# A vision block with a top-2 mixture of experts on one core: expert results scattered by an adding DMA instead of gathered at the end

## The chip, the cores and the metric

One core of a Trainium2 chip. The time is that of one execution on the device in microseconds; for the kernel before it is the median of 3 runs. The profile is one execution of its own.

## What is computed

32 images of 96x96 are cut into 36 patches each; with two class tokens that makes 38 tokens an image, 1216 in all, of width 256. One attention layer follows (16 heads of 64), then a mixture of 8 experts of which each token uses 2:

```python
h = tok(x); h = concatenate([cls_tok, h])            # 32 x 38 x 256
h = h + attention(layernorm(h))                      # causal, w_u, b_u
probs = softmax(layernorm(h) @ W_router)             # 8 experts
top_k_probs, top_k_idx = top_k(probs, 2)
top_k_probs = top_k_probs / (sum(top_k_probs) + 1e-8)
gate = silu(r @ W_gate[e] + b_gate[e]); up = r @ W_up[e] + b_up[e]
expert_out = (gate * up) @ W_out[e] + b_out[e]       # 256 -> 512 -> 256
h = h + sum over the two experts of weight * expert_out
```

## The kernel before

Everything is float32; each product is made of three (high part by high, high by low, low by high), so every weight and every activation is split into a high and a low part.

**Attention stage.** The tokens go in 4 groups of 8 images (304 tokens), each in three blocks of 114, 114 and 76 rows (`NS`). `turn_steps` writes out one order of steps, which every engine walks through with its own part of each step. Per group, after the projection the residual stream is in `H` (12 blocks of rows in SBUF), the normed rows are in `xn2`, and `choose` (parts 0 to 5, on VectorE) finds the two experts and their weights; `rank` on TensorE and `place` on VectorE find the row in its expert's region for each token. `scatter` on GpSimd writes the rows of `xn2` with 6 indirect DMAs a group into `Xs` in DRAM (8 regions). This is done in the next group's turn, and for the last group behind the loop.

**Between the stages.** VectorE makes the table `tab` (counts, first block and last block of each expert); each engine reads it into registers (`all_bounds`, 8 reads). Then VectorE works out, for each token, the position of its two results in `Ys` (`posy`, `posy_i`).

**Expert stage.** The experts go one after the other, each in blocks of 128 rows; here there are 23 blocks. For block j:
- SP reads the rows, `xs<-Xs` (L592); TensorE transposes them (`rows`), ScalarE and VectorE make `bTh`, `bTl`.
- TensorE: `gate_or_up` twice into banks 0 and 1, `rows` of the next block, `outputs` of the block before (bank 4), `hidden_transposes`.
- VectorE: `hidden` (adds the biases, multiplies into `hid`, L1447), `rows_lo`, `add_bo` (adds `b_out` to the results of the block before, into `ysb`, L1437), `hidden_lo`. `ysb` is one buffer.
- ScalarE: SiLU, the high parts, and `store_y`: `Ys<-ysb` (L849).

After the blocks of expert e, ScalarE converts the gate and up weights of expert e+2 (L827), VectorE its output weights, and GpSimd makes their low parts (`split_lo`, L659, three operations), and then issues the loads of expert e+4 into the freed `raw` buffer (L480). TensorE waits for `s_wlo` of an expert before its first block.

**The end.** When all blocks of experts 0 to 6 are stored, GpSimd gathers the rows of each token's lower-numbered expert from `Ys`, 12 indirect DMAs (L720), and when all are stored, those of the higher-numbered one, 12 more. VectorE adds weight times row to `H` (L1476), and SP stores each finished block of `H` (L600).

Of the kernel before, what the change touches and what calls it, by code (L numbers as in the profile page):

```python
# [5 lines left out]
F32 = mybir.dt.float32  # L6
# [37 lines left out]
CHOOSE, PLACE = 26, 9  # L44
# [6 lines left out]
MAXBLOCKS = (2 * TOKENS + EXPERTS * P) // P  # L51


def vit_tower(nc, x, cls_tok, tok_W, tok_b, tok_class, tok_pos, w_q, w_k, w_v, w_u, b_u,
# [13 lines left out]
    Xs = nc.dram_tensor("Xs", (EXPERTS * REGION, EMB), F32, kind="Internal").ap()  # L68
    Ys = nc.dram_tensor("Ys", ((MAXBLOCKS + 1) * P, EMB), F32, kind="Internal").ap()
    with ctx:  # L70
# [15 lines left out]
        zero = sb("zero", [P, EMB])  # L86
# [6 lines left out]
        yshift = sb("yshift", [P, EXPERTS])  # L93
# [4 lines left out]
        xn2 = sb("xn2", [P, NSUB, EMB])  # L98
# [4 lines left out]
        pw = sb("pw", [P, NSUB, EXPERTS])  # L103
# [12 lines left out]
        hot = sb("hot", [P, GROUPS + 1, 2, NSUB, EXPERTS])  # L116
        posf = sb("posf", [P, GROUPS + 1, 2, NSUB])
        wst = sb("wst", [P, GROUPS + 1, 2, NSUB])
        posy = sb("posy", [P, GROUPS, 2, NSUB])
        posy_i = sb("posy_i", [P, GROUPS, 2, NSUB], U32)  # L120
# [3 lines left out]
        sty = sb("sty", [P, EXPERTS])  # L124
# [52 lines left out]
        ysb = sb("ysb", [P, EMB])  # L177
        ty = sb("ty", [P, GROUPS, 2, NSUB, EXPERTS])
        st8 = sb("st8", [P, EXPERTS, EXPERTS])
        nbc = sb("nbc", [P, EXPERTS, MAXNB])  # L180
        gath = [r.rearrange("p (b e) -> p b e", e=EMB) for r in raw]
# [14 lines left out]
        s_ys0 = sem("s_ys0")  # L196
# [10 lines left out]
        s_yst = sem("s_yst")  # L207

        s_gath = [[sem(f"s_gath{k}_{i}") for i in range(n)] for k, n in enumerate((GROUPS, BLOCKS))]
        s_out = sem("s_out")  # L210
# [39 lines left out]
        s_posy = sem("s_posy")  # L250
# [18 lines left out]
        s_add = sem("s_add")  # L269
# [23 lines left out]
        def turn_steps(attention, following):  # L293
# [24 lines left out]
            for t in range(NQ + 7):  # L318
# [15 lines left out]
                if t < 4:  # L334
                    add("choose", t)
# [28 lines left out]
                if t in (6, 7):  # L364
                    add("choose", t - 2)
# [100 lines left out]
        outd = out.rearrange("b t e -> (b t) e")  # L466

# [31 lines left out]
        def clear_tails(eng, experts, done):  # L499
# [3 lines left out]
            for e in experts:  # L503
                count = eng.value_load(tab[0:1, 0, e:e + 1], min_val=0, max_val=TOKENS)
                eng.dma_start(Xs[bass.ds(count + e * REGION, P), :], zero[:]).then_inc(done, 16)
# [24 lines left out]
        def _(sp):  # L530
# [20 lines left out]
            for i in range(3):  # L551
# [11 lines left out]
            sp.dma_start(Ys.rearrange("(b p) e -> p b e", p=P),  # L563
                          zero[:].rearrange("p (b e) -> p b e", b=1).broadcast_to([P, MAXBLOCKS + 1, EMB])
                          ).then_inc(s_ys0, 16)
            with sp.Fori(1, GROUPS - 1) as g:
# [940 lines left out]
```

## Time and profile before

| what | us |
|---|---|
| median of 3 runs (lowest, highest) | 542.69 (539.94, 543.76) |
| the profiled execution, own time | 541.02 |
| its span, first to last instruction | 539.0 |
| TensorE busy (share of the span) | 429.8 (80%) |
| VectorE busy | 287.7 (53%) |
| ScalarE busy | 212.9 (40%) |
| GpSimd busy | 171.0 (32%) |
| first rows of the expert stage asked for | 372.9 |
| TensorE's last product | 506.4 |
| first and last gather issued | 496.5, 531.1 |

The profiled execution took 2.0 us more than its span, and 1.7 us less than the median. Times in the rows are us from the start of the span. PE is TensorE, PEld its weight loads, DVE VectorE, ACT ScalarE, POOL GpSimd; a q behind a name is the engine's sequencer. Idle time of an engine that nothing waits for costs nothing; so the chain of waits and the stretches are read before the busy times. Clock shares are of 2.4 GHz.

### The profile page before, as it was taken

The numbers are of one execution on the slowest core, as the hardware profiler recorded it, in microseconds if no ns is written. First come the engines' busy times: TensorE is split into PE (matmuls) and PEld (weight loads), VectorE is DVE, ScalarE is ACT, GpSimd is POOL, SyncE is SP. The second block draws the span as 40 slices with busy tenths as digits, with TensorE's granted clock in tenths as the row PEclk, the third lists the DMA queues.
The fourth block names the chain that finished last, engine by engine and source line by source line (L and its number), as shares of the span: only waits on it lengthen the run. The fifth ranks groups of instructions, "written<-read, shape, count | busy, mean of one in ns | idle before, by whom it ended". The sixth has DMA issues, their size and how long they took to land.

```text
span 539.0 us, 10355 instructions
## 1 busy us (share of the span) xinstructions
PE 429.8 (80%) x3128; PEld 376.7 (70%) x3128; DVE 287.7 (53%) x829; ACT 212.9 (40%) x519; POOL 171.0 (32%) x153
## 2 busy tenths in 40 slices
PE   0361799999999999999999998830999999899400
PEld 0361688889888998888898887830887887778400
DVE  1547216665246574166652466554477677677532
ACT  0251267534476433675343555510144344443100
POOL 3017000421004120004210053705245467542774
PEclk9995699999999999999999999775799999999955
DMA  7586001300003000001060012024736437431334
GB/s 122 181 276 220 2 1 25 91 2 2 0 0 93 19 0 0 0 0 47 12 221 1 1 44 84 2 78 134 273 88 206 166 92 258 138 97 50 95 96 116
DMA packets 29407, 44.92 MB, mean 83 GB/s; under 512 B 5971, under 2 KB 21094, under 8 KB 29254
## 3 DMA queue, kind: packets, MB, share of 16 engines
q1 hardware_dynamic: 15414, 22.31, 14.1%
q0 software_dynamic: 7776, 15.09, 9.3%
q10 hardware_dynamic: 6192, 7.21, 4.8%
q8 instruction: 12, 0.20, 0.1%
q14 instruction: 13, 0.11, 0.1%
HBM read 32.34 MB, written 12.22 MB: 83 GB/s over the span
## 4 chain that ended last, share of the span: by engine, by line
PE 57%; issue 12%; DVE 8%; DMA 8%; POOL 6%; SPq 5%; ACT 2%; ACTq 1%; POOLq 0%; DVEq 0%
PE bank L875 12%; PE bank L877 11%; PE bank L876 11%; PE bank L961 8%; POOL raws L720 5%; PE bank L985 5%; PE bank L972 3%; DMA PP<-in_L_attn_w_u_dram 3%; DMA xs<-Xs 3%; SPq L548 2%; DVE Wkl L1154 2%; PE bank L1114 2%; PE bank L956 2%; PE bank L884 1%; DVE hid L1447 1%
## 5 line engine op out<-in xcount | busy, mean ns | idle before, releaser
L642 POOL DMA_INDIRECT Xs<-xn,pos_i x30 | 33.9, 1130 | 142.3 <-DVE pos_i L1235 134.7
L1320 DVE TENSOR_REDUCE rowmax<-bank 114x4 f32<-114x456 f32 (+1 forms) x48 | 27.6, 576 | 55.0 <-PE bank L961 53.1
L788 ACT ACTIVATE PP<-bank,nmax 114x114 f32<-114x114 f32 (+1 forms) x192 | 50.0, 348 | 7.2 <-DVE nmax L1324 5.0
L961 PE MATMUL bank<-KT,QT 64*114 64x114 f32 (+1 forms) x384 | 45.8, 259 | 0.0
L961 PEld LDWEIGHTS bank<-KT,QT 64*114 64x114 f32 (+1 forms) x384 | 37.8, 165 | 10.7 <-issue 10.7
L985 PE MATMUL bank<-V,PP 114*114 114x65 f32 (+1 forms) x384 | 41.7, 253 | 0.0
L985 PEld LDWEIGHTS bank<-V,PP 114*114 114x114 f32 (+1 forms) x384 | 39.4, 173 | 0.0
L659 POOL TENSOR_TENSOR Wgl<-raws,Wgh 128x1024 fp32r<-128x1024 f32 x8 | 19.2, 2395 | 56.1 <-ACT Wgh L827 51.5
L720 POOL DMA_INDIRECT raws<-Ys,posy_i x24 | 29.0, 1209 | 16.4 <-issue 16.4
L776 ACT ACTIVATE V<-bank 114x512 f32<-114x512 f32 (+1 forms) x24 | 14.3, 597 | 48.4 <-PE bank L877 48.4
L798 ACT ACTIVATE PP<-bank 114x456 f32<-114x456 f32 (+1 forms) x48 | 24.1, 503 | 21.3 <-PE bank L972 20.8
L884 PE MATMUL bank<-ident,Xr 48*128 48x48 f32 x144 | 14.6, 244 | 22.0 <-DVE Xr L1247 22.0
L669 POOL TENSOR_TENSOR rstd<-veps,minus_half 114x1 f32<-114x1 f32 (+1 forms) x12 | 6.7, 555 | 76.8 <-DVE veps L1258 76.8
L875 PE MATMUL bank<-Woh,hTh 128*128 (+1 forms) x96 | 29.3, 305 | 1.5 <-DVE hTl L1451 1.5
L884 PEld LDWEIGHTS bank<-ident,Xr 48*128 48x128 f32 x144 | 12.6, 158 | 25.2 <-issue 24.9
L844 ACT ACTIVATE hTh<-bank 128x512 fp32r<-128x512 f32 x23 | 13.8, 599 | 39.0 <-PE bank L1114 39.0
L875 PE MATMUL bank<-Wuh,OTh 128*114 128x256 f32 (+1 forms) x96 | 27.9, 290 | 0.5 <-DVE OTl L1159 0.3
L875 PE MATMUL bank<-xTh,Wkh 128*128 128x304 f32 x64 | 20.8, 326 | 8.7 <-DVE Wkl L1154 8.7
L876 PE MATMUL bank<-Wul,OTh 128*114 128x256 f32 (+1 forms) x96 | 27.3, 284 | 0.0
L877 PE MATMUL bank<-Wuh,OTl 128*114 128x256 f32 (+1 forms) x96 | 27.3, 284 | 0.0
L840 ACT ACTIVATE gact<-gsum 128x512 f32<-128x512 f32 x23 | 14.4, 628 | 32.3 <-DVE gsum L1442 32.3
L876 PE MATMUL bank<-Wol,hTh 128*128 (+1 forms) x96 | 27.1, 283 | 0.0
(205 smaller groups left out, 1318.6 us busy)
## 6 DMA issues: line engine op xcount, KB each, us to landing
Ys<-zero SPq DMA_DIRECT2D x1, 3584.0 KB, 20.3
X<-in_x_dram SPq DMA_DIRECT2D x32, 108.0 KB
raws<-in_L_ffn_W_gate_dram POOLq DMA_DIRECT2D x6, 512.0 KB, 4.4
raws<-in_L_ffn_W_up_dram POOLq DMA_DIRECT2D x6, 512.0 KB, 5.1
raws<-in_L_ffn_W_out_dram POOLq DMA_DIRECT2D x6, 512.0 KB, 6.3
Ys<-ysb ACTq DMA_DIRECT2D x24, 128.0 KB, 1.7
xs<-Xs SPq DMA_DIRECT2D x23, 128.0 KB, 2.6
bgu<-in_L_ffn_b_gate_dram ACTq DMA_DIRECT2D x6, 256.0 KB, 3.9
```

Source lines behind the costliest of these rows:

```text
L642: pool.indirect_dma_start(out=Xs, out_offset=bass.IndirectOffsetOnAxis(ap=pos_i[0:NS[s], k, s:s + 1], axis=0), in_=xn2[0:NS[s], s, :], in_ ...
L659: pool.tensor_tensor(lo, raw[k][:, j * 1024:(j + 1) * 1024], hi.bitcast(F32), ALU.subtract).then_inc(s_wlo, 1)
L720: pool.indirect_dma_start(out=gath[k][0:n, b, :], out_offset=None, in_=Ys, in_offset=bass.IndirectOffsetOnAxis(ap=posy_i[0:n, b // NSUB, k ...
L788: ins = act.activation(Pr[0:n, r, h * n:(h + 1) * n], T.bank_of(("S", i))[0:n, h * n:(h + 1) * n], ACT.Exp, bias=nmax[0:n, r, h:h + 1], sc ...
L798: act.activation(PT[0:n, r, 0:4 * n], T.bank_of(use)[0:n, 0:4 * n], ACT.Copy).then_inc(s_tpact, 1)
L875: pe.matmul(dst, a_hi, b_hi, start=first, stop=False)
L876: pe.matmul(dst, a_hi, b_lo, start=False, stop=False)
L877: return pe.matmul(dst, a_lo, b_hi, start=False, stop=last)
L884: ins = pe.transpose(T.bank_of(("x", c))[:, w * XP:(w + 1) * XP], Xr[0:XP, c % 2, w, :], ident[0:XP, 0:XP])
L961: ins = pe.matmul(dst[0:n, h * n:(h + 1) * n], QT[r, half * 4 + h, t], KT[r, half * 4 + h, t], start=False, stop=(h == 3))
L985: ins = pe.matmul(T.bank_of(use)[0:n, h * (HD + 1):(h + 1) * (HD + 1)], PT[0:n, r, h * n:(h + 1) * n], V[0:n, s, (half * 4 + h) * 2 + par, :],
L1320: dve.tensor_reduce(rowmax[0:n, r, :], T.bank_of(use)[0:n, 0:4 * n].rearrange("p (h k) -> p h k", h=4), AX.X, ALU.max).then_inc(s_rm, 1)
```

## The change

- `Ys` and its clearing write are gone. `Acc` in DRAM has a row for each token and 128 spare ones. While the attention stage runs, SP stores the 12 blocks of `H` into it, and the rows of `pads` into the spare rows.
- A row of `Xs` now has 272 numbers: the 256 normed ones, the 8 router probabilities of the token divided by the sum of its top two, and the token's number. Spare rows carry a number of a spare row of `Acc`. `choose` has five parts; the last writes weights and numbers into `xn2`, now ahead of `place`.
- For each block SP reads the last 16 numbers of the rows into `iw` with a second DMA. VectorE multiplies `hid` and the output bias by the row's weight of the expert, so `ysb` holds weighted rows. `ysb` is a ring of four.
- GpSimd takes each block over: it copies the token numbers to `idx`, the rows to `res` and issues an indirect DMA that **adds** `res` onto the rows of `Acc`. Each waits for the landing of the one before. This is for the blocks of experts 0 to 6, in the order: the blocks of expert e, then the split (and load) of expert e+2 as before.
- After the last of these SP copies `Acc` to the output in one DMA. Then for each block of expert 7 GpSimd gathers the block's rows from `Acc`, adds `ysb`, and scatters the sum to the output (spare rows are out of bounds and left out).
- ScalarE's stores, VectorE's sums at the end, the 24 gathers and the 12 stores of `H` to the output are gone.

```diff
+            sp.wait_ge(s_dset, NDSET)
+            sp.dma_start(Acc[TOKENS:TOKENS + P, :], pads[:, 0:EMB]).then_inc(s_acc0, 16)
+            def store_rows(T, g, i):
+                mm_done(sp, T, g, ("proj", i))
+                sp.dma_start(Acc[bass.ds(g * GT + AT[i], NS[i]), :],
+                             H[0:NS[i], bass.ds(g * NSUB + i, 1), :].rearrange("p a e -> p (a e)")
+                             ).then_inc(s_acc0, 16)
...
-                    sp.dma_start(xs[:], Xs[bass.ds(row, P), :]).then_inc(s_xs, 16)
+                    sp.dma_start(xs[:], Xs[bass.ds(row, P), 0:EMB]).then_inc(s_xs, 16)
+                    sp.wait_ge(s_iw, j * 16 + 16)
+                    sp.dma_start(iw[:, bass.ds(j + 1, 1), :].rearrange("p a n -> p (a n)"),
+                                 Xs[bass.ds(row, P), EMB:ROW]).then_inc(s_iw, 16)
...
+            sp.wait_ge(s_sct, at[EXPERTS - 1] * 16 + 32)
+            sp.dma_start(outd.rearrange("(a r) e -> a (r e)", r=4),
+                         Acc[0:TOKENS, :].rearrange("(a r) e -> a (r e)", r=4)).then_inc(s_bulk, 16)
...
+            pool.wait_ge(s_tab, 1)
             pool.wait_ge(s_xs, 16)
             for k in range(2):
                 load_expert(pool, 2 + k, k, s_raw2)
-            for e in range(2, EXPERTS):
+            def split_expert(e):
...
+            def index_of(tile, j, done):
+                wait_first(pool, s_iw, j * 16 + 16)
+                pool.tensor_copy(tile[:], iw[:, bass.ds(j, 1), EXPERTS:EXPERTS + 1].rearrange("p a n -> p (a n)")
+                                 .bitcast(U32)).then_inc(done, 1)
+                wait_first(pool, done, j + 1)
+            def ring(j):
+                return ysb[:, bass.ds(j % NRING, 1), :].rearrange("p a n -> p (a n)")
+            def scatter_add(j):
+                wait_first(pool, s_sct, j * 16 + 16)
+                index_of(idx, j, s_idx)
+                pool.sem_inc(s_idxg, 1)
+                wait_first(pool, s_ysb, j + 1)
+                pool.tensor_copy(res[:], ring(j)).then_inc(s_res, 1)
+                wait_first(pool, s_res, j + NRING + 1)
+                pool.indirect_dma_start(out=Acc, out_offset=bass.IndirectOffsetOnAxis(ap=idx[:, 0:1], axis=0),
+                                        in_=res[:], in_offset=None, compute_op=ALU.add).then_inc(s_sct, 16)
+            def sum_and_scatter(k, first):
+                j = (first + k).with_bounds(min_val=EXPERTS, max_val=MAXBLOCKS)
+                index_of(idxg, j, s_idxg)
+                pool.indirect_dma_start(out=gath[:], out_offset=None, in_=Acc,
+                                        in_offset=bass.IndirectOffsetOnAxis(ap=idxg[:, 0:1], axis=0)
+                                        ).then_inc(s_gath, 16)
+                wait_first(pool, s_sct, j * 16 + 16)
+                index_of(idx, j, s_idx)
+                wait_first(pool, s_gath, k * 16)
+                wait_first(pool, s_ysb, j + 1)
+                pool.tensor_tensor(res[:], ring(j), gath[:], ALU.add).then_inc(s_res, 1)
+                wait_first(pool, s_res, j + NRING + 1)
+                pool.indirect_dma_start(out=outd, out_offset=bass.IndirectOffsetOnAxis(ap=idx[:, 0:1], axis=0),
+                                        in_=res[:], in_offset=None, bounds_check=TOKENS - 1, oob_is_err=False
+                                        ).then_inc(s_sct, 16)
+            pool.tensor_copy(iw[:, 0, :], pads[:, EMB:ROW]).then_inc(s_res, NRING)
+            pool.wait_ge(s_acc0, 16 * (BLOCKS + 1))
...
+            pool.memset(res[:], 0.0).then_inc(s_idx0, 1)
+            pool.indirect_dma_start(out=Acc, out_offset=bass.IndirectOffsetOnAxis(ap=pad_ids, axis=0),
+                                    in_=res[:], in_offset=None, compute_op=ALU.add).then_inc(s_sct, 16)
             at = all_bounds(pool)
+            for e in range(EXPERTS - 1):
+                with pool.Fori(at[e], at[e + 1]) as j:
+                    scatter_add(j)
+                if e + 2 < EXPERTS:
+                    split_expert(e + 2)
+            scatter_add(at[EXPERTS - 1])
+            wait_first(pool, s_sct, at[EXPERTS - 1] * 16 + 32)
+            pool.wait_ge(s_bulk, 16)
+            with pool.Fori(1, at[EXPERTS] - at[EXPERTS - 1] + 1) as k:
+                sum_and_scatter(k, at[EXPERTS - 1])
+            wait_first(pool, s_sct, at[EXPERTS] * 16 + 32)
...
-                act.wait_ge(s_ysb, j + 1)
-                act.dma_start(Ys[bass.ds(j * P, P), :], ysb[:]).then_inc(s_yst, 16)
...
+                    step(dve.scalar_tensor_tensor(out=sm[:], in0=tpr[:, :, 0], scalar=1e-8, in1=tpr[:, :, 1],
+                                                  op0=ALU.add, op1=ALU.add))
                     step(dve.reciprocal(ri[:], sm[:]))
+                    step(dve.tensor_tensor(weights, pr[:], bc3(ri[:]), ALU.mult), False)
+                    step(dve.tensor_copy(row_ids, idu[:]), False)
+                    step(dve.tensor_scalar(idu[:], idu[:], live_ids[:, 0:1], None, ALU.add))
...
                 dve.wait_ge(s_y, j + 1)
-                dve.wait_ge(s_yst, j * 16 + 1)
-                dve.tensor_tensor(ysb[:], bank[4][:, 0:EMB],
-                                  bo[:, bass.ds(e, 1), :].rearrange("p a n -> p (a n)"), ALU.add).then_inc(s_ysb, 1)
+                dve.wait_ge(s_res, j + 1)
+                flat_iw = iw[:].rearrange("p j n -> p (j n)")
+                dve.scalar_tensor_tensor(out=ysb[:, bass.ds(j % NRING, 1), :].rearrange("p a n -> p (a n)"),
+                                         in0=bo[:, bass.ds(e, 1), :].rearrange("p a n -> p (a n)"),
+                                         scalar=flat_iw[:, bass.ds(j * (ROW - EMB) + e, 1)],
+                                         in1=bank[4][:, 0:EMB], op0=ALU.mult, op1=ALU.add).then_inc(s_ysb, 1)
...
+                dve.wait_ge(s_iw, j * 16 + 32)
+                dve.scalar_tensor_tensor(out=hid[:], in0=gact[:],
+                                         scalar=iw[:, bass.ds(j + 1, 1), e:e + 1].rearrange("p a n -> p (a n)"),
+                                         in1=usum[:], op0=ALU.mult, op1=ALU.mult).then_inc(s_hid, 1)
```

## Rows read from the trace of the kernel before

**Rows 1.** Stretches: start:end, length, busy PE PEld DVE ACT POOL, clock, DMA share, GB/s

```profile
90.00:363.00 273.00, 258.68 (x2112) 230.48 (x2112) 144.00 (x524) 131.52 (x371) 59.48 (x60) 0.97 0.12 36
363.00:375.50 12.50, 0.00 (x0) 0.00 (x0) 6.23 (x30) 0.00 (x0) 6.75 (x6) 0.50 0.51 145
391.00:505.00 114.00, 107.24 (x630) 90.49 (x628) 81.78 (x133) 44.89 (x76) 61.12 (x36) 1.00 0.45 135
505.00:539.00 34.00, 1.63 (x12) 1.43 (x12) 11.11 (x25) 0.00 (x0) 22.04 (x19) 0.57 0.38 103
```

**Rows 2.** The chain that ended last, from 484 us: start, length, what

```profile
493.75 1.72 DMA Ys<-ysb
...
495.51 0.98 issue
496.49 1.21 POOL raws L720
...
531.15 4.11 DMA raws<-Ys,posy_i
```

**Rows 3.** ScalarE's first and last conversion; the multiply into `hid` by line

```profile
396.41 1.06 ACT L827 ACTIVATE Wgh<-raws 128x1024 fp32r<-128x1024 f32 x1 [0.23 <-issue]
...
478.41 1.06 ACT L827 ACTIVATE Wgh<-raws 128x1024 fp32r<-128x1024 f32 x1 [0.28 <-issue]
...
L1447 DVE TENSOR_TENSOR hid<-gact,usum x23: 691/745/1445, 383.6 to 502.1; 128x512 f32<-128x512 f32 x23
```

**Rows 4.** GpSimd in order of time: start, length, line

```profile
397.56 2.41 POOL L659 TENSOR_TENSOR Wgl<-raws,Wgh 128x1024 fp32r<-128x1024 f32 x1 [17.30 <-ACT Wgh L827]
...
402.73 2.40 POOL L659 TENSOR_TENSOR Wol<-raws,Woh 128x1024 fp32r<-128x1024 f32 x1
...
406.86 0.77 POOL L480 DMA_DIRECT2D raws<-in_L_ffn_W_out_dram  x1
...
440.14 2.41 POOL L659 TENSOR_TENSOR Wol<-raws,Woh 128x1024 fp32r<-128x1024 f32 x1
```

**Rows 5.** TensorE in order of time, first products of experts 3 and 4

```profile
432.80 0.47 PE L875 MATMUL bank<-Wgh,bTh 128*128 128x512 f32 x1
...
443.69 0.47 PE L875 MATMUL bank<-Wgh,bTh 128*128 128x512 f32 x1
```

**Rows 6.** VectorE: after the last rank (in order of time); sums of the tail, grouped

```profile
362.11 0.18 DVE L1228 TENSOR_TENSOR rk<-bank,region 114x24 f32<-114x24 f32 x1 [1.10 <-PE bank L920]
...
L1476 DVE SCALAR_TENSOR_TENSOR H<-raws,wst,H 114x256 f32<-114x256 f32 (+1 forms) x24 | 10.8, 482 | 17.7 <-DMA raws<-Ys,posy_i 17.7
```

**Rows 7.** GpSimd's small operations: a wait on itself, a copy, a sum

```profile
2.04 0.28 POOL L612 TENSOR_SCALAR_AFFINE_SELECT ident<-ident 128x128 f32<-128x128 f32 x1 [0.24 <-POOL before L610]
...
5.42 0.43 POOL L631 COPY mask<-mask 114x304 bf16<-114x304 bf16 x1
...
L675 POOL TENSOR_TENSOR H<-H,bu 114x256 f32 (+3 forms) x12 | 8.7, 729 | 11.6 <-DVE xn L1307 11.6
```

**Rows 8.** SP's table reads by line; GpSimd's last load before the phase

```profile
L492 SPq TENSOR_LOAD <-tab x7: 274/423/773, 366.8 to 371.4; - x7
...
379.46 0.80 POOL L480 DMA_DIRECT2D raws<-in_L_ffn_W_out_dram  x1
```

**Rows 9.** From issue to landing: gathers, scatters; then issues with KB and median us

```profile
DMA to landing us min/median/max: 3.5/3.8/5.0
...
DMA to landing us min/median/max: 3.1/3.5/7.4
...
Ys<-zero SPq DMA_DIRECT2D x1, 3584.0 KB, 20.3
...
raws<-in_L_ffn_W_out_dram POOLq DMA_DIRECT2D x6, 512.0 KB, 6.3
...
xs<-Xs SPq DMA_DIRECT2D x23, 128.0 KB, 2.6
...
bo<-in_L_ffn_b_out_dram SPq DMA_DIRECT2D x1, 1024.0 KB, 4.7
```

More of the change, by code:

```diff
@@ L206, in vit_tower @@
         s_xs = sem("s_xs")
-        s_yst = sem("s_yst")
-        s_gath = [[sem(f"s_gath{k}_{i}") for i in range(n)] for k, n in enumerate((GROUPS, BLOCKS))]
-        s_out = sem("s_out")
+        s_iw = sem("s_iw")
+        s_res = sem("s_res")
+        s_idx = sem("s_idx")
+        s_idx0 = sem("s_idx0")
+        s_idxg = sem("s_idxg")
+        s_gath = sem("s_gath")
+        s_bulk = sem("s_bulk")
+        s_sct = sem("s_sct")
+        s_iota = sem("s_iota")
         s_set = sem("s_set")
@@ L466, in vit_tower @@
         outd = out.rearrange("b t e -> (b t) e")
+        pad_ids = pads[:, IDCOL:IDCOL + 1].bitcast(U32)
+        row_ids = xn2[:, :, IDCOL].bitcast(U32)
+        weights = xn2[:, :, EMB:EMB + EXPERTS]
         def wait_first(eng, s, value):
@@ L504, in clear_tails @@
                 count = eng.value_load(tab[0:1, 0, e:e + 1], min_val=0, max_val=TOKENS)
-                eng.dma_start(Xs[bass.ds(count + e * REGION, P), :], zero[:]).then_inc(done, 16)
+                eng.dma_start(Xs[bass.ds(count + e * REGION, P), :], pads[:]).then_inc(done, 16)
         def x_view(T, c):
@@ L562, in _ @@
             load_x(1)
[L563 to L566, printed above, removed]
-                sp.wait_ge(s_xr, g * CK + CK)
-                load_x(g + 1)
+            sp.wait_ge(s_dset, NDSET)
[5 more added lines that the diff above has]
+                             ).then_inc(s_acc0, 16)
+            with sp.Fori(0, GROUPS - 2) as g:
+                sp.wait_ge(s_xr, (g + 1) * CK + CK)
+                load_x(g + 2)
+                for i in range(NSUB):
+                    store_rows(LOOP, g, i)
+            store_rows(LOOP, GROUPS - 2, 0)
             sp.wait_ge(s_mm, LOOP.before(GROUPS - 2, "mm") + LOOP.mm.index(("emb", NSUB - 1)) + 1)
@@ L572, in _ @@
             load_expert(sp, 1, 1, s_raw)
+            for i in range(1, NSUB):
+                store_rows(LOOP, GROUPS - 2, i)
+            store_rows(LAST, GROUPS - 1, 0)
             sp.wait_ge(s_mm, LAST.start["mm"] + LAST.mm.index(("v", 2 * NSUB - 1)) + 1)
@@ L576, in _ @@
                 load_bias(sp, e, e)
+            for i in range(1, NSUB):
+                store_rows(LAST, GROUPS - 1, i)
             sp.wait_ge(s_mmdve, END["dve"])
@@ L1182, in step @@
                         wait_first(dve, s_ro, done[0])
-                h = [hot[:, bass.ds(turn, 1), k].rearrange("p a s e -> p (a s) e") for k in range(2)]
+                h = [hot[:, k] for k in range(2)]
                 if part == 0:
@@ L1243, in place @@
                 step(dve.memset(live[:], 1.0))
+                step(dve.memset(live_ids[:], float(GT)))
             def reorder(c):
@@ L1379, in _ @@
             turn(LAST, GROUPS - 1)
-            for part in range(4):
+            for part in range(5):
                 choose(GROUPS, part)
@@ L1460, in _ @@
                 with dve.Fori(at[e], at[e + 1]) as j:
-                    hidden(j, e % 2)
+                    hidden(j, e)
                     rows_lo(j + 1)
```

122 lines of the change are left out of this document (35 added, 87 removed).

## The prediction

> **What bounds the kernel now.** I read the stretches first [rows 1]: from 391 to 505 us TensorE is busy 107 of 114 us at full clock; after 505 it does 1.6 us in 34. So there are two parts, an expert phase that TensorE paces and a tail without it. The chain of waits [rows 2] names the tail: the store of the last block of expert 6 lands, 0.98 us later GpSimd issues the first gather at 496.49, then 24 issues at a step of 1.43 us, the last at 531.15; it lands 4.11 us later, and a sum and the store of a block follow. The tail is GpSimd's issue rate, not the data. The 23 blocks of the phase begin their multiply into `hid` from 383.6 to 502.1 [rows 3], 5.4 us apart in the mean.
>
> Then I read what GpSimd does in the phase, since the change gives it 21 scatters there. ScalarE's conversions, six pairs [rows 3], mark the ends of experts 0 to 5; the blocks between them are 3, 3, 4, 2, 3, 3, and 2 and 3 for the last two experts (the first gather waited for store 20). After each of experts 0 to 5 GpSimd makes the low parts of the expert two ahead, 397.56 to 405.13 the first time, **7.6 us a split**, and in four cases it issues the loads of a later expert, to 407.63, **2.5 us** [rows 4]. TensorE can't begin an expert before its split is done. The split of expert 4 now ends at 442.55 and TensorE begins that expert at 443.7 [rows 4, 5]: 1.1 us of slack.
>
> **What goes.** The gathers and the sums of the tail; 24 stores of `ysb` on ScalarE's queue; VectorE's positions after `tab`; the 3584 KB clearing write early on. Only the first is on the path. After the positions VectorE waits for the first rows in any case, ScalarE has half its time free in the phase, and the clearing write stands behind the weights on its own queue. All three count nothing; the range covers a microsecond of them. The wait of the last `ysb` for its buffer also goes; TensorE's last outputs are late there next.
>
> **What is hidden.** The 13 stores of `H` rows and pads go on SP where the DMA share is 0.12 [rows 1]; each waits for a projection that comes ahead of the next thing SP waits for. Weights and ids are written by VectorE while TensorE ranks: five short operations, and it sat idle 1.10 us for that rank [rows 6]. `iw` is a second DMA behind `xs`, issued a block ahead of its use (`xs` lands in 2.6 us [rows 9], a block lasts 5.4). The two multiplies by a scalar on VectorE: an operation of this kind on 256 columns takes 0.48 us in all [rows 6]; if the scalar cost 0.1 us a block, 2.3 us in the case that TensorE sets the pace, which it doesn't in the forecast.
>
> **What is added on GpSimd, one scatter.** It is a serial chain: wait for the landing of the scatter before, copy the index, wait, copy the rows to `res`, wait, issue, land. To wake and copy the index 0.25 (an estimate; the operation is one element wide); 0.24 for a wait on its own result; the copy of 128x256 lies between 0.43 (304 columns of 2 bytes) and 0.73 (256 columns, two inputs), nearest the first, 0.45 [rows 7]; 0.30 before the DMA [rows 4]. With register steps **1.3 us** (bounds 1.0 and 1.8). Landing: plain scatters took 3.1 to 7.4 us, median 3.5 [rows 9]; no row shows an adding one. It can't be below the plain one, since it also fetches what it adds to: lower end 3.1. Upper end: a fetch in series, one read of `xs` on top, 3.5 + 2.6 = 6.1. I take **4.0**, nearer the plain one, since the rows of one DMA should overlap. A full scatter is then 5.3 us, all of TensorE's block; one that a split follows hides its landing and costs 1.3 + 1.13 = 2.4.
>
> GpSimd's first loads end at 380.3 (379.46 + 0.80). Its table reads, eight as on SP (366.8 to about 372.4), are 5.6 us more, and the clearing scatter stands behind 3 MB of weights whose last part lands 6.3 us after 379.46 [rows 8, 9]. Both say that the loop begins at about **387**; block 0 has its `ysb` by then.
>
> Here GpSimd's own order decides: the blocks of an expert are scattered, then comes its split, and nothing runs beside another. From 387 to the landing of scatter 20:
> 15 full scatters x 5.3 = 79.5; 6 short x 2.4 = 14.4; 6 splits x 7.6 = 45.6; 4 loads x 2.5 = 10.0; 4 x 0.8 = 3.2 for the scatter queued behind 1.5 MB just issued (an estimate from the 6.3 that `W_out` takes). Sum 152.7, end **539.7**.
>
> Is GpSimd ever idle in it? I followed both. It reaches split 2 at 400.0 (ScalarE is ready at 397.5) and ends it at 407.6, in time. Split 3 ends at 431.5, expert 3 begins at 432.8 [rows 5], in time. Split 4 ends at 460.7 against 443.7: **TensorE stands 17 us before expert 4**. Split 5 ends at 479.3, 6 at 503.2, 7 at 523.8, each 2 to 10 us after TensorE is through with the expert before. The ring of four holds: block 6 is copied out at about 435, `ysb` 10 wants its place at 438. So GpSimd is the bound from 400 on. TensorE restarts at half clock, as it does after its idle stretch 363 to 375.5 [rows 1]; with blocks twice as long for the 7 us that this took to end, under 4 us each time, and `ysb` is wanted later than that.
>
> **The new tail.** The copy of `Acc` to the output is 1216 KB. 1024 KB (`bo`) landed in 4.7; the 3584 KB of zeros give 20.3 x 1216/3584 = 6.9 [rows 9]. I take 6.0 (4.7 to 8). Then three blocks: 0.55 for the index and to the issue, 3.8 to land the gather [rows 9], 0.83 the sum, 0.30, 1.13 the issue of the scatter = 6.6, twice; the third until landing 0.55 + 3.8 + 0.83 + 0.3 + 3.5 = 9.0: 22.2. `ysb` 23 is there by about 545 and wanted at 563. So 539.7 + 6.0 + 22.2 + 0.5 for the end = 568.4, against a span of 539.0: **+29.4 us**. On the profiled execution's 541.02 that is 570.4; the median of the runs is 1.7 higher, 572. I say 571.
>
> From landing to landing the new tail takes 28.2 us, the old one 43.5 (from 495.5). That gain is real; GpSimd's queue takes it back and more.
>
> **Bounds.** 1.0 and 3.1, copy 4.7, gathers 3.5: 15 x 4.1 + 6 x 2.1 + 58.8 = 132.9, three blocks 20.9, end 546.0, time 548 to 550. 1.8 and 6.1, copy 8, gathers 5.0: 15 x 7.9 + 17.4 + 58.8 = 194.7, three blocks 26.4, end 616.6, time 619.
>
> **Rivals.**
> 1. The add fetches in series (landing 6.1): 15 x 7.4 + 14.4 + 58.8 = 184.2, end 599.9, time 602. For it: twice the transfers in memory. Against: nothing shows a row that waits for another within one DMA. 0.17.
> 2. An add of 128 whole rows lands as the read of `xs` does, 2.6 us, and so do the gathers. Full scatter 3.9: sum 131.7, copy 4.9, three blocks 17.7, end 541.8, time 544: no change. Against it: no indirect DMA here landed under 3.1 [rows 9]. 0.07. The Trainium skill, "DMA: Bandwidth & Descriptors", Anatomy of one DMA, puts a DMA from GpSimd at 2.0 us plus the bytes over 436 GB/s, so 2.3 us for 128 KB, an estimate of that page by which this rival would hold; the rows differ from it.
> 3. The other side: GpSimd keeps up, and only the shorter tail counts. `ysb` 20 is there at 493.7, its scatter lands by 498.5; + 6.0 + 22.2 + 0.5 = 527.2, time 529 to 531. Its place is split 4. From 397.5 three splits, two loads and two queue terms take 29.4 of the 46.2 us until 443.7; 16.8 are left for five full and two short scatters, so it decides at a full scatter of 2.4 us. The smallest landing alone is 3.1. Against it, then, every row; for it, only that GpSimd's serial order is read from the code and not from a row. 0.08.
>
> **How the numbers follow.** Forecast 0.64 (548 to 594), the rivals 0.17, 0.07 and 0.08, slower than all bounds 0.04. The range leaves out rivals 2 and 3 and the slowest ends: 546 to 603. Within 1% is about what a measurement tells from no change. Faster by more: rival 3 and the edge of 2, 0.10; within: the rest of 2, 0.07; slower: 0.83.
>
> **What the changed profile would show.** GpSimd busy or waiting for its own DMA from 400 on, and no long wait for ScalarE. Scatters 5.3 us apart within an expert. TensorE with gaps in front of experts, the first and largest before expert 4, about 17 us. A last adding scatter that lands near 540, a copy of 6 us with every engine idle, three steps of 6.6. Without the gap at expert 4 I am wrong in GpSimd's sum: landing or copy is far shorter than [rows 7, 9] say. With the gap there and the time off, it is the landing of the adding DMA, which counts fifteen times.

## The result, and the profile after

The changed kernel takes **595.4 us** (median of 4 runs, 592.98 to 598.72) against 541.3 for the kernel before (537.21 to 543.76): ratio **1.101, 95% interval 1.092 to 1.110**. The profiled execution took 592.98, its span is 591.2. The forecast was 571 (546 to 603): slower, as forecast, but by 52 us of span in place of 29.

First the stretches (start:end, length, busy PE, PEld, DVE, ACT, POOL, clock, DMA share, GB/s). They answer to [rows 1].

```profile
90.00:363.00 273.00, 257.56 (x2087) 230.11 (x2085) 139.56 (x511) 129.39 (x366) 60.33 (x61) 0.96 0.13 40
...
387.00:559.00 172.00, 123.59 (x647) 102.17 (x645) 113.06 (x134) 45.88 (x77) 99.83 (x93) 0.85 0.38 88
559.00:591.20 32.20, 2.37 (x17) 1.92 (x16) 2.14 (x5) 0.60 (x1) 9.43 (x15) 0.62 0.17 59
```

The attention stage is as it was. From 387 to 505 us, 118 us, TensorE of the kernel before was busy 110.9 us at a granted clock of 1.00; the same phase now fills 172 us with TensorE busy 123.6 at 0.85, since its clock fell to half while it stood for microseconds at a time (0.50 from 410 to 414, at the end of a stand of 7.2 us). The tail lasts 32.2 us against 34.0. All of the loss is in the expert phase, so I read GpSimd there in order of time (start, length, idle before it); the rows answer to [rows 4].

```profile
402.00 0.19 POOL L744 COPY idx<-iw 128x1 uint32 x1 [3.61 <-DMA iw<-Xs]
402.65 0.40 POOL L757 COPY res<-ysb 128x256 f32 x1 [0.46 <-POOL idx L744]
403.85 1.56 POOL L759 DMA_INDIRECT Acc<-res,idx  x1 [0.80 <-POOL res L757]
404.84 2.95 POOL L686 TENSOR_TENSOR Wgl<-raws,Wgh 128x1024 fp32r<-128x1024 f32 x1
407.16 2.93 POOL L686 TENSOR_TENSOR Wpl<-raws,Wph 128x1024 fp32r<-128x1024 f32 x1
409.45 2.92 POOL L686 TENSOR_TENSOR Wol<-raws,Woh 128x1024 fp32r<-128x1024 f32 x1
412.68 0.79 POOL L487 DMA_DIRECT2D raws<-in_L_ffn_W_gate_dram  x1 [0.31 <-POOL Wol L686]
...
416.91 1.69 POOL L759 DMA_INDIRECT Acc<-res,idx  x1 [0.85 <-POOL res L757]
```

This is the serial order that the prediction followed. The wait ahead of the first copy is put down to `iw<-Xs`, but the `iw` it needs was there a block earlier; the add issued at 396.81 lands just then, so it is the landing. From 388.4 us to the last landing GpSimd waits only 0.5 us for rows (`ysb`); the rest is its own work, its waits on its own results and the landings of its own adds. The adds, as a line (shortest, median and longest ns; first and last start) and from issue to landing in us:

```profile
L759 POOL DMA_INDIRECT Acc<-res,idx x21: 1559/1576/1999, 390.4 to 554.8; - x21
...
DMA to landing us min/median/max: 3.7/3.9/5.5
```

Next, who waited for whom from 387 to 559 (us in total, times, the longest):

```profile
PE bank L1180 <- DVE hid L1498: 27.4, 16, 8.1
...
PE bank L941 <- POOL Wol L686: 19.7, 2, 10.5
```

The second row is the forecast gap in front of experts: 9.3 us before expert 4 and 10.5 before expert 7. The first was not foreseen. It comes from VectorE; here is VectorE in the same stretch of time, and in a second fence `hid` as a line (shortest, median, longest ns):

```profile
404.18 0.69 DVE L1494 TENSOR_TENSOR usum<-bank,bgu 128x512 f32<-128x512 f32 x1 [0.70 <-PE bank L943]
405.15 7.78 DVE L1498 SCALAR_TENSOR_TENSOR hid<-gact,iw,usum 128x512 f32<-128x512 f32 x1 [0.28 <-DVE usum L1494]
412.86 0.41 DVE L1476 TENSOR_TENSOR bTl<-bank,bTh 128x256 fp32r<-128x256 f32 x1
...
429.98 8.71 DVE L1498 SCALAR_TENSOR_TENSOR hid<-gact,iw,usum 128x512 f32<-128x512 f32 x1 [0.27 <-DVE usum L1494]
...
464.40 8.21 DVE L1472 CAST Woh<-raws 128x1024 fp32r<-128x1024 f32 x1
```

```profile
L1498 DVE SCALAR_TENSOR_TENSOR hid<-gact,iw,usum x23: 750/751/8711, 383.1 to 558.4; 128x512 f32<-128x512 f32 x23
```

`hid` takes 0.75 us, but the one that began 0.3 us after GpSimd's first split operation (404.84) took 7.78 us and ended 0.56 us after the third (412.37). The others are 8.71, 7.50 and 3.87, each ending some 0.56 us after a third split. The one of 8.71 had begun 0.63 us ahead of the first split (430.61). In [rows 3] the longest was 1.45. It is not `hid` alone: VectorE's conversion of `Woh`, 0.68 us elsewhere, took 8.21 beside the splits from 464.50 to 472.05; nothing waited for that one.

Last the tail, from the chain that ended last (start, length, what), with the row of GpSimd's last DMA in order of time in a fence of its own:

```profile
554.84 3.74 DMA Acc<-res,idx
558.59 5.52 DMA out_dram<-Acc
...
565.63 2.80 DMA gath<-Acc,idxg
...
572.58 2.76 DMA gath<-Acc,idxg
...
579.43 2.75 DMA gath<-Acc,idxg
```

```profile
584.20 1.02 POOL L775 DMA_INDIRECT out_dram<-res,idx  x1 [0.90 <-POOL res L773]
```

The last scatter is issued at 584.20 and lands 2.1 us later, at 586.3; the span ends 4.9 us after that. The three steps are 6.9 us apart; the forecast was 6.6.

### The profile page after: what moved, and what is told of

It reads as the page before. It is cut to its first block, busy times and chain, and to the rows that moved or that the text cites. A ratio compares the mean times of both kernels' runs of the same rounds, so it can differ in the third digit from the quotient of the medians.

```text
span 591.2 us, 10761 instructions
## 1 busy us (share of the span) xinstructions
PE 446.9 (76%) x3128; PEld 389.0 (66%) x3128; DVE 302.0 (51%) x786; ACT 212.5 (36%) x519; POOL 199.5 (34%) x212
## 4 chain that ended last, share of the span: by engine, by line
PE 48%; issue 14%; DMA 12%; DVE 11%; POOL 7%; SPq 4%; ACT 1%; POOLq 1%; DVEq 0%; ACTq 0%
PE bank L941 10%; PE bank L943 9%; PE bank L942 9%; PE bank L1027 7%; DMA Acc<-res,idx 5%; DVE hid L1498 5%; PE bank L1051 4%; PE bank L1038 3%; DMA PP<-in_L_attn_w_u_dram 3%; DVE Wkl L1219 2%; SPq L555 2%; PE bank L1022 2%; DMA gath<-Acc,idxg 1%; POOL Wol L686 1%; POOL Wgl L686 1%
## 5 line engine op out<-in xcount | busy, mean ns | idle before, releaser
L1498 DVE SCALAR_TENSOR_TENSOR hid<-gact,iw,usum 128x512 f32<-128x512 f32 x23 | 42.2, 1833 | 6.3 <-DVE usum L1494 5.7
L759 POOL DMA_INDIRECT Acc<-res,idx x21 | 34.0, 1619 | 17.8 <-POOL res L757 16.6
L941 PE MATMUL bank<-Wgh,bTh 128*128 128x512 f32 x46 | 23.3, 506 | 20.8 <-POOL Wol L686 19.7
L1180 PE MATMUL bank<-ident,hid 128*128 128x128 f32 x92 | 16.4, 305 | 28.0 <-DVE hid L1498 27.6
L1180 PEld LDWEIGHTS bank<-ident,hid 128*128 128x128 f32 x92 | 10.6, 151 | 32.4 <-DVE hid L1498 32.4
L941 PE MATMUL bank<-Wuh,OTh 128*114 128x256 f32 (+1 forms) x96 | 29.1, 303 | 0.5 <-DVE OTl L1224 0.3
L1492 DVE TENSOR_TENSOR gsum<-bank,bgu 128x512 f32<-128x512 f32 x23 | 15.9, 689 | 26.3 <-PE bank L943 21.2
L942 PE MATMUL bank<-Wul,OTh 128*114 128x256 f32 (+1 forms) x96 | 28.5, 297 | 0.0
```

The source lines that it names most:

```text
L759: pool.indirect_dma_start(out=Acc, out_offset=bass.IndirectOffsetOnAxis(ap=idx[:, 0:1], axis=0), in_=res[:], in_offset=None, compute_op=AL ...
L941: pe.matmul(dst, a_hi, b_hi, start=first, stop=False)
L942: pe.matmul(dst, a_hi, b_lo, start=False, stop=False)
L1180: ins = pe.transpose(bank[3][:, t], hid[:, t], ident[:])
L1498: dve.scalar_tensor_tensor(out=hid[:], in0=gact[:], scalar=iw[:, bass.ds(j + 1, 1), e:e + 1].rearrange("p a n -> p (a n)"), in1=usum[:], o ...
```

## The experiments

Theory T at the start: GpSimd's own chain sets the end. R1: VectorE, held up beside the splits, sets it. R3: the adding itself is the price. Medians are in us, ratios (with their 95% interval) are to the kernel before in the same session, and three timed rounds were made unless another number is given. Code is shown shortened; `...` marks what is left out.

**a, the adding.** Plain writes in place of adds; the output is then not the block's.

```
-    in_=res[:], in_offset=None, compute_op=ALU.add).then_inc(s_sct, 16)
+    in_=res[:], in_offset=None).then_inc(s_sct, 16)
```

> Leaves the adding out: each block's rows are written to Acc in place of being added to it, everything else as changed. Theory T (GpSimd's serial chain of scatters and splits sets the end, its terms are waits, copies and the landing itself): the landing falls by a few tenths of a microsecond at most, 15 full scatters by 0.3 is 5 us, so 588 to 595 us. Rival R3 (the adding is what costs, because each add reads Acc before it writes): landing near 2.6 us and issue near 0.9 us, 1.0 to 1.5 us less for each of some 18 scatters, so 565 to 575 us.

Measured: 578.8, ratio 1.072 (1.066 to 1.077), so 17 us less: between the two. The rows, of the run with plain writes, answer to those of the adds above:

```profile
L759 POOL DMA_INDIRECT Acc<-res,idx x21: 966/987/1037, 389.4 to 544.2; - x21
...
DMA to landing us min/median/max: 2.4/2.7/5.3
```

Adding costs GpSimd 0.6 us more per issue, and the landing, counted from the start of the issue, comes 1.2 us later. That includes the 0.6. T's few tenths are refuted; R3's sizes of the operations are right, its time not: GpSimd now waits 6.4 us for `ysb` and TensorE 42.4 for `hid`, which is held up in all six splits, so another bound catches part of the gain. That TensorE waits 15 us more for `hid` and the time still falls by 17 says that GpSimd's chain, and not `hid`, is the bound of the changed kernel.

**b, `hid` without the weight.** The output is then not the block's.

```
-    dve.scalar_tensor_tensor(out=hid[:], in0=gact[:], scalar=iw[...], in1=usum[:], ...)
+    dve.tensor_tensor(hid[:], gact[:], usum[:], ALU.mult).then_inc(s_hid, 1)
```

> Leaves the weight out of the hidden rows: VectorE's hid is a plain product of two tiles again, as before the change. Both theories expect its long executions (8.7, 7.8, 7.5 us against 0.75) to be gone. Theory T (GpSimd's serial chain sets the end, and VectorE's and TensorE's stalls lie beside it): 590 to 597 us, within 1% of the changed kernel. Rival R1 (VectorE, held up by GpSimd's splits, delays TensorE and that sets the end): four stalls of some 7 us go, 565 to 572 us.

Measured: 600.0, ratio 1.112 (1.105 to 1.118). That is 3 us above T's 590 to 597, though within its 1% of the changed kernel, and 28 above R1. But what both expected is refuted too: the plain product is held up as well, in three places, again until the last split ends. The line of `hid`, then in the view of who waited for whom TensorE's wait for the weights:

```profile
L1498 DVE TENSOR_TENSOR hid<-gact,usum x23: 691/692/5684, 382.7 to 565.6; 128x512 f32<-128x512 f32 x23
```

```profile
PE bank L941 <- POOL Wol L686: 43.2, 3, 22.5
```

So it is not the three-input form. TensorE waits 12.7 us for `hid` (27.4 in the changed kernel) and 43.2 for `Wol` (19.7): it saves time at one place and stands at the other, because GpSimd's chain gives the weights no sooner. R1 as the bound of the changed kernel is refuted in so far as half of this wait went and nothing was gained; the other half was not taken away here. Why the chain itself ran longer than in the changed kernel (five landings of 5.7 to 7.1 us) stays open.

**c, no splits in the expert phase** (one round). The products take the low parts of an earlier expert, the output products those of expert 0; this part of the edit, on TensorE, is not shown.

```
-    for j in range(2):
-        pool.wait_ge(s_whi_a, (e - 2) * 2 + j + 1)
-        split_lo(e, e % 2, j)
+    pool.wait_ge(s_whi_a, (e - 2) * 2 + 2)
     pool.wait_ge(s_whi_d, e - 1)
-    split_lo(e, e % 2, 2)
+    pool.sem_inc(s_wlo, 3)
```

> Leaves GpSimd's low parts of the weights of experts 2 to 7 out: GpSimd only waits for the conversions and passes the signal on, and the products take the low parts of an earlier expert. Theory T: 45.2 us of splits leave GpSimd's chain, but the landings of the 6 scatters in front of them are no longer hidden (6 by 3.6 us, 21.4), so 24 us less, about 571 us. Rival R1 (TensorE's stalls set the end): the stalls behind the splits (27 us) and the two gaps ahead of experts 4 and 7 (20 us) all go, about 548 us.

Measured: 563.0 (2 runs), ratio 1.043 (1.035 to 1.050). 8 us under T, 15 over R1. The 21 issues stand from 391.6 to 523.8, at steps of 5.9 to 8.2 us, the last landing is at 527.5, and `hid` is never above 0.99 us. GpSimd's chain alone, 136 us with nothing held up, is thus longer than TensorE's 118 us from 387 to 505 in the kernel before.

**d, one split at a time.**

```
+    ...
+    if e > 0:
+        split_expert(e + 1, 0)
+        scatter_add(at[e])
+        split_expert(e + 1, 1)
+        scatter_add(at[e] + 1)
+        split_expert(e + 1, 2)
+    ...
```

> Nothing left out: GpSimd's three splits of an expert's weights no longer stand in a row, but one each behind the first two scatters' issues of the expert before it and one ahead of them, so that each runs while an add lands. Theory T: 21 scatters of 6.5 us with the splits inside, 4 loads of 2.3 us, 146 us in place of 170, about 571 us if TensorE, which now gets the third split two scatters later, adds no wait; up to 585 us if each expert starts later for it. Rival R1: TensorE's stalls behind VectorE become shorter, since only one split stands beside each hid (2.5 us in place of 7.5), but the chain of GpSimd is not the bound, and the time lies at 575 to 595 us.

Measured: 589.4, ratio 1.091 (1.085 to 1.096), 6 us less. T's 571 to 585 missed; R1's range, 575 to 595, holds the time, but it is wide and TensorE's wait for `hid` (13.6) is half of what it was without a like gain. T's caveat is what happened, at a higher price: GpSimd waits 15.7 us for `ysb`, in seven places (0.5 in the changed kernel), and TensorE 26.5 for `Wol`, in four. Each now waits for the other.

**e, direct adds.** The two copies go, which needs fixed addresses: the block counts of this input are written in and GpSimd's loop over blocks is written out, so its loop steps go too.

```
-    index_of(idx, j, s_idx)
-    pool.tensor_copy(res[:], ring(j)).then_inc(s_res, 1)
-    wait_first(pool, s_res, j + NRING + 1)
-    pool.indirect_dma_start(out=Acc, ... ap=idx[:, 0:1] ... in_=res[:], ...)
+    pool.indirect_dma_start(out=Acc, ... ap=iw[:, j, EXPERTS:EXPERTS + 1] ... in_=ysb[:, j % NRING, :], ...)
```

> Nothing left out, but the block counts of this input are written into GpSimd's program, so that each add takes its indices and rows straight from iw and ysb, without the two copies and the waits behind them; each still waits for the landing of the one before. Theory T (GpSimd's serial chain, with 1.9 to 2.0 us of copies and waits around each landing, sets the end): a full scatter falls from 6.5 to 4.6 us (15 of them, 29 us) and a short one from 3.0 to about 1.6 (6 of them, 8 us), so 37 us less if nothing else becomes the bound, about 558 us. Rival R1 (VectorE and TensorE held up beside the splits set part of the end): they become the bound as soon as the chain is shorter, only 15 to 25 us less, 570 to 580 us.

Measured: 577.8, ratio 1.068 (1.061 to 1.075): 18 us less, which is R1's number (T said 558). GpSimd's chain did become short, as its rows show beside VectorE's of the same stretch (run with direct adds, start and length):

```profile
414.49 1.58 POOL L761 DMA_INDIRECT Acc<-ysb,iw  x1 [4.77 <-DMA iw<-Xs]
419.84 1.64 POOL L761 DMA_INDIRECT Acc<-ysb,iw  x1 [3.77 <-DMA iw<-Xs]
```

```profile
413.73 0.48 DVE L1489 SCALAR_TENSOR_TENSOR ysb<-bo,iw,bank 128x256 f32 x1
...
419.09 0.48 DVE L1489 SCALAR_TENSOR_TENSOR ysb<-bo,iw,bank 128x256 f32 x1
```

Each add starts 0.27 us after the `ysb` that it needs (414.21, 419.57), whatever the label says. So GpSimd waits for TensorE here, and TensorE waits for `hid`, 36.1 us from 395 to 540:

```profile
PE bank L1185 <- DVE hid L1503: 36.1, 17, 7.4
```

**f, direct adds without the splits** (one round; the edits of c and e together, so with wrong low parts as in c).

> As the run with direct adds, and besides it leaves the low parts of the weights of experts 2 to 7 out on GpSimd (the products take those of an earlier expert). Against the run without splits and with copies (563 us). Theory T: 21 scatters of 4.6 us and 4 loads of 4 us are shorter than TensorE's 114 us for the 23 blocks, so TensorE is the bound as before the change, the last add lands near 509 to 512 us, and the tail of 32.6 us follows: 543 to 548 us. Rival (the chain of adds is still the bound, because landings grow beside the transfers of xs, iw and weights): 555 us or more.

Measured: **533.9** (2 runs), ratio 0.985 (0.979 to 0.991): 1.5% under the kernel before, and 9 us below T's range, since the last add landed at 500.5 and not at 509 to 512. From 388 to 501 us TensorE is busy 110 us of 113 at full clock:

```profile
388.00:501.00 113.00, 109.93 (x636) 91.74 (x637) 79.43 (x133) 44.96 (x76) 43.34 (x33) 1.00 0.58 134
```

The 21 adds, each waiting for the landing of the one before, fit under TensorE once neither copies nor splits stand beside them. The steps between them are 4.7 to 6.9 us. The longer ones lie beside loads of weights or of biases: the one of 6.9, with a landing of 5.9, began at 475.27, 25 us after the last load of weights, with the loads of the biases `bgu` (two of 256 KB, from ScalarE) issued at 476.4. The landing is not the bound.

**g, no wait for the landing within an expert**, on top of e. The places of `ysb` in the ring then come free only at the next expert's first add.

```
-    pool.wait_ge(s_sct, j * 16 + 16)
+    if j - 1 in FIRSTS:
+        e = FIRSTS.index(j - 1)
+        pool.wait_ge(s_sct, j * 16 + 16)
+        pool.sem_inc(s_res, FIRSTS[e] - FIRSTS[e - 1] if e else 1)
```

> Nothing left out: direct adds as in the run of that name, and an add waits for the landing of the one before only at the first block of an expert (rows of one expert are distinct), so most landings lie beside the next issue. Theory T: GpSimd's chain falls to about 21 by 1.9, 7 landings of 2 to 4 us, 45 of splits and 9 of loads, some 115 us, no longer than TensorE's 114: 545 to 555 us. Rival R1 (hid, held up by the splits, three or four times by 7 us, then sets TensorE's end): 560 to 572 us, no better than the run with direct adds alone.

Measured: 575.4, ratio 1.060 (1.053 to 1.067), not to be told from e (577.8). T missed by 20 us, R1 by 3 above its upper end. GpSimd waits 26.3 us for `ysb`, TensorE 34.3 for `hid`. Taking the landings away gives next to nothing while `hid` is held up.

**h, direct adds and one split at a time** (the edits of d and e together).

> Nothing left out: direct adds, each waiting for the landing before it, and one split at a time ahead of the first two adds of an expert and behind the second. Theory T: the splits go mostly under landings (3.7 us each, a split 2.5), so 21 by 4.6, 9 of loads and some 10 of splits left over, 116 us, about TensorE's own 114: 545 to 558 us. Rival (TensorE gets the third split later and GpSimd then waits for the rows of the next expert, as with the copies, where that took 15.7 us): 560 to 570 us.

Measured: 568.8, ratio 1.050 (1.045 to 1.056): the rival. TensorE waits 16.1 us for `hid` and 12.1 for `Wol`, GpSimd 8.5 for `ysb`.

**i, a break between the splits**, on top of e.

```
     split_lo(e, e % 2, j)
+    pool.wait_ge(s_wlo, e * 3 + j + 1)
```

> Nothing left out: the run with direct adds (578 us), and GpSimd waits for its own signal behind each of an expert's first two splits, so that the three no longer run without a break. Theory T2 (VectorE's hid, begun beside a split, ends only when GpSimd's unbroken run of splits ends; TensorE waited 36.4 us for hid in the run with direct adds): a hid meets one split of 2.4 us at most, so TensorE's wait falls to 10 to 20 us and the time to 555 to 568 us. Rival (hid is held up by the splits' work in all, whether or not there is a break between them): hid stays at 7 to 8.7 us in six places and the time at 578 us, or some 5 us more for the added waits.

Measured: 574.4, ratio 1.061 (1.055 to 1.067). The mechanism of T2 is as expected: a `hid` that begins beside the first split ends 0.55 us after it, and no longer with the third.

The splits, then `hid`, in order of time (run with the break):

```profile
398.49 2.93 POOL L687 TENSOR_TENSOR Wgl<-raws,Wgh 128x1024 fp32r<-128x1024 f32 x1
401.50 2.70 POOL L687 TENSOR_TENSOR Wpl<-raws,Wph 128x1024 fp32r<-128x1024 f32 x1
404.28 2.38 POOL L687 TENSOR_TENSOR Wol<-raws,Woh 128x1024 fp32r<-128x1024 f32 x1
```

```profile
398.65 3.32 DVE L1504 SCALAR_TENSOR_TENSOR hid<-gact,iw,usum 128x512 f32<-128x512 f32 x1 [0.28 <-DVE usum L1500]
```

The longest `hid` is now 3.32 us and TensorE's wait for it 12.5. Only the time did not follow (T2 said 555 to 568): TensorE stands 19.9 us for `Wol` instead. With the hold-up shortened, the chain gives the weights too late, as in b.

**j, the splits on VectorE**, on top of e, one in each of the first three blocks of the expert before (block counts written in).

```
+    if 0 < e < EXPERTS - 1 and n < 3:
+        split(e + 1, n)
     hidden_lo(j)
```

> Nothing left out: direct adds, and the low parts of the weights of experts 2 to 7 are computed by VectorE, one each in the first three blocks of the expert before (both in the second block where it has two), with the block counts of this input written in. Theory T2 (GpSimd's splits cost twice, by their time in GpSimd's chain and by holding hid up): all 18 leave GpSimd, hid is back at 0.75 us, and VectorE's own 18 by some 1.2 us, 21 us, fall mostly into its idle time, so 540 to 550 us against 534 without any splits. Rival (VectorE becomes the bound, since its five operations of a block already take 3.7 of TensorE's 5.0 us): 21 us on top of 534, 555 us.

Measured: 558.1, ratio 1.035 (1.030 to 1.040): 20 us better than e, 24 worse than f, so nearer the rival. `hid` is 0.753 us at its longest, and TensorE's wait for it is 0.0. VectorE's 18 splits of 1.22 us are 22 us. How much of the 24 is VectorE's time and how much the later weights (TensorE waited 11.9 us for `Wol`, GpSimd 15.7 with its loads) was not separated.

**k, the kernel before without the splits** (c's edit made there).

> The kernel before, with only GpSimd's low parts of the weights of experts 2 to 7 left out (the products take those of an earlier expert). Theory T2: in the kernel before the splits begin as soon as each part is converted, with a wait between them, TensorE waits 1.1 us for hid in all, and they lie beside TensorE's work: within 1% of the kernel before, 537 to 542 us. Rival (the splits cost the kernel before as much as the direct version, 44 us, because they hold VectorE in either): below 525 us.

Measured: 537.1, ratio 0.992 (0.988 to 0.995): T2. The same 18 operations cost the kernel before 3 us, and 44 with direct adds in the changed one (e against f). Without them in either, the kernel with direct adds (f, 0.985) is less than 1% ahead of the kernel before (0.992).

**l, g and i together** (five rounds).

> Nothing left out: direct adds, an add waits for the landing of the one before only at an expert's first block, and GpSimd waits for its own signal between splits. Alone, the first of these gave 575 us (TensorE waited 34 us for hid, GpSimd 26 us for ysb) and the second 574 us (hid back to 12 us, but TensorE waited 20 us for Wol, because GpSimd's chain of adds was late). Theory T3 (two bounds of nearly the same length, GpSimd's chain and TensorE held up through hid, and only taking both away helps): 553 to 563 us. Rival (the splits' own 7.5 us, behind the adds of the expert before, still decide when TensorE gets Wol, whatever the landings do): 570 to 576 us.

Measured: **556.8**, ratio 1.029 (1.025 to 1.034): T3. Neither the shorter chain (g against e, 2.4 us) nor the break between splits (i against e, 3.4) gave more alone than the runs of e lie apart (574.3 to 582.0); together they give 21. TensorE's wait for `hid` is 11.7 us, as in i. One wait of l comes from g's edit: VectorE stands 16.0 us in all until a place in the ring of four is free, and TensorE behind it. The longest time, VectorE's row and then TensorE's (run with both, in order of time):

```profile
463.55 0.48 DVE L1493 SCALAR_TENSOR_TENSOR ysb<-bo,iw,bank 128x256 f32 x1 [10.65 <-POOLq L760]
```

```profile
464.94 0.58 PE L950 MATMUL bank<-Woh,hTh 128*128 x1 [8.56 <-DVE hTl L1513]
```

Expert 2 has four blocks, and their places are given back only when the add behind the next splits and weight loads (issued at 454.85, landed 8.0 us later) is through. A longer ring was not tried, and how the 23 us from l to f divide up stays open.

## Why the prediction was right in sign and short in size

**The mechanism held.** GpSimd's serial order is the bound of the changed kernel: halving TensorE's wait for `hid` gained nothing (b), shortening the chain did, even with more of that wait (a), and so did c and e. The clearing, the stores of `H`, `iw` and the end of GpSimd's loads were costed at nothing, and the attention stage is equal to a microsecond. Splits and loads measured 45.2 and 9.2 us, forecast 45.6 and 10.0.

**The term that was mis-sized is the full scatter**, "1.3 us" of copies and waits and a landing of "4.0". The loop ran from 388.4 to 558.6, 170.2 us in place of 152.7:

| term | forecast | measured |
|---|---|---|
| 15 full scatters | 79.5 (5.3 each) | 98.0 (6.53 each) |
| 6 short | 14.4 (2.4) | 17.8 (2.96) |
| 6 splits, 4 loads | 55.6 | 54.4 |
| 4 scatters queued behind loads | 3.2 | in the full ones |
| start of the loop | 387 | 388.4 |
| tail after the last landing | 28.7 | 32.6 |

Taken with the queue term, the full scatters are 15.3 us over, and it is the overhead that was mis-sized: 1.3 us forecast, 2.4 measured in the mean (6.53 less a mean landing of 4.1), 17 us over in fifteen. The copies were sized well (0.19 and 0.40). But GpSimd's wait on its own copy was 0.46, not the 0.24 of [rows 7]; the wait ahead of the indirect DMA was 0.80 or more, for which I took the 0.30 that stands ahead of a plain load in the kernel before, the row of another kind of DMA; and some 0.3 pass from a landing to the first copy. That makes 2.2; in five of the fifteen the copies and waits took 0.3 to 1.0 longer.

The landing was sized right: 3.7 to 4.9 in the full scatters, 61.5 us in all, where the forecast had 15 x 4.0 and 3.2 for the queue. The longest, 5.5, was hidden behind a split. The queue term was tied to the weight loads alone, and the rows show two kinds of loads. The adds right behind weight loads landed in 3.9, 4.6, 3.8 and 4.3, issued 2.7 us after the last load; in l, issued 1.1 us after it, the same four took 5.7 to 8.0. And the landings of 4.9 (396.81), 5.5 (463.51) and 4.9 (519.51) belong to adds that began within 0.8 us of the issue of the bias loads `bgu`, the first of them ahead of any weight load of the phase. c points the same way: its last five steps, after the last load of either kind, are 5.9 to 6.4 us, those before them 5.9 to 8.2. No run takes either load away. The prediction's last sign of being wrong ("with the gap there and the time off, it is the landing") therefore points at the wrong term.

The short scatters were over by 0.56 each: 1.9 to 2.3 us to the issue in place of 1.3, and then 1.0 until the split begins, where I had 1.13. The longer issue of an add, 1.57, does not count there, since the first split begins inside it.

**The time and the range.** 595.4 lies just above the part of the range that was the forecast's own (548 to 594) and 7 us under rival 1's 602, whose mechanism, a landing of 6.1 us, the rows refute. That the whole range holds the time is in part luck: it was stretched for a landing that did not come, and an overhead filled it.

**The gap before expert 4** came at the right place with 9.3 us in place of 17. Split 4 ended 11 us later than forecast (472.0 against 460.7), but TensorE was later still, since it had stood behind two long `hid` (7.78 and 8.71), each followed by a stretch at half clock: the stalls share the same slack.

**The tail** was 3.9 us longer. The gathers landed in 2.8 (forecast 3.8), the waits on own results took back what that gave, and the span ran on 4.9 us after the last scatter had landed, where I had put 0.5.

**What the prediction did not have at all** is the hold-up of VectorE. In the changed kernel no run shows a cost of it, since the chain hides it; as soon as the chain is shorter it decides. Rival 3 asked only whether GpSimd keeps up; e and g show a second obstacle, and l that both have to go. Rival 1's landing of 6.1 is refuted as the usual price (median 3.9), rival 2's 2.6 also; a plain indirect write did land in 2.7 (a). The estimate from the Trainium skill, "DMA: Bandwidth & Descriptors", Anatomy of one DMA, 2.3 us for 128 KB, is nearer that than the 3.5 of [rows 9] that I leaned on, and 1.6 under the adding one.

**Where the 54 us are.** From the changed kernel, 18 us go with the copies and their waits (e), 44 more with the splits (f), and then it is some 8 under the kernel before. The order of removal matters: the splits alone give 32 (c). Why the splits cost 3 us in the kernel before (k) is seen in part: there GpSimd has nothing else to do, starts the first 0.09 us after ScalarE's first conversion (397.47, [rows 3, 4]), and ends 1.1 us ahead of TensorE's need [rows 4, 5]. Its `hid` met the first split in all six turns and was through 0.55 us after it (1.29 to 1.45 us long), while that of b, the same operation, was held to the third. One trait of the traces fits: in the kernel before the conversion that the second split waits for ended 0.9 us after the first split had begun, so GpSimd had a wait to stand in between the two, as in i; in a, b and the changed kernel both conversions were over before the first split began. In three turns of e GpSimd had this wait too, but there `hid` began 2.2 to 2.3 us into the first split, as the second was due, and was held to the third. No run tests this: one that starts GpSimd's splits at another moment was not made.

## What to carry to other kernels

Before work is moved onto an engine that is idle most of the time, write its queue down in order and count every wait on its own results and every landing, each from a row of the same kind of operation; idle share says nothing about a serial chain. When a fix gives nothing, look at who waits now: two bounds of nearly equal length hide each other, and only a run with both removed shows it. On this chip unbroken runs of GpSimd operations beside VectorE's products of two SBUF tiles, or beside a conversion like that of `Woh`, are to be broken up or placed where VectorE can wait; by itself that gained nothing clear here (i), together with the shorter chain 21 us (l).

## What the runs showed of the hardware

- GpSimd's splits hold up a VectorE product of two tiles in SBUF for the whole of an unbroken run of them (7.78 us over three operations), not just for one; with a wait between them it ends with the first (3.32). `bTl`, which reads one tile and PSUM, took its 0.41 right beside a split (at 401.90 in i). The Trainium skill, "SBUF — State Buffer", SBUF: two separate sides and Who interferes with whom, has VectorE and GpSimd share a pair of ports that the first to start holds for its whole instruction, and names a VectorE instruction with two inputs in SBUF beside a GpSimd instruction that reads SBUF. The traces agree on `hid` and `bTl`. They differ in two things: the hold over three instructions goes beyond one, and a `hid` that had begun 0.63 us ahead of the first split (429.98 in the changed kernel) was held just as long (8.71).
- A conversion from one tile in SBUF to another, `Woh<-raws` of 128x1024, was held up in the same way: 8.21 us in place of 0.68.
- In the changed kernel the records of the three splits overlap (2.95 long, 2.3 apart). That is no mark of the hold-up: in a they are 2.4 long and 2.3 apart, and `hid` was held for 6.7 to 8.2 us in all six turns.
- An adding indirect DMA of 128 rows of 1 KB takes GpSimd 1.57 us to issue and lands 3.9 us (median) after the start of the issue; the same without the adding 0.99 and 2.7. The longest landings in the changed kernel (4.9, 5.5, 4.9) stood beside two bias loads of 256 KB on ScalarE's queue.
- GpSimd's wait on its own result costs 0.46 us ahead of a copy, 0.80 ahead of the indirect DMA that writes it out, and 0.31 ahead of a plain load behind a split. An add in e began 0.27 us after VectorE's `ysb`.
- A wait for several signals is labelled with one of them: in e the label says `iw`, the times say `ysb`.
